# Two layers of attention and expert mixture: expert shares sent with the rows, keys in halves, steps reordered

## The edit

Layer 1's shares of the experts are computed round by round (GpSimd takes the differences, ScalarE the exponentials, GpSimd writes them into the row, which grows from 129 to 138 numbers); VectorE turns them into a weight for each row of an expert's window, and scales the expert's result before it is scattered. At the end VectorE only adds the two loaded results. Their places in memory, and the rows of a window, are numbered so that a partition's rows lie side by side. The replicated keys are sent in two halves, and the clearing of a region is moved to later rounds. The steps of the first block table are put between other steps of VectorE, one round earlier. The first layer's copied weights have four buffers and are copied one turn earlier. In layer 1 the gathered rows of batches 4 and 5 are scaled and added last in a round. The warm-up of TensorE before layer 1's experts has 44 products where it had 16.

```diff
-ROW = D + 1
+ROW = D + 10
 XLB = 3
+LATE = 6
...
-    m.w1b = sb("w1b", [P, 2, F0])
+    m.w1b = sb("w1b", [P, 4, F0])
...
+
+            def k_rows(L, first, end):
                 if L == 1:
                     sp.wait_ge(sem.kst_ok, 2)
                 for part, i in sorted((part, i) for i, part in enumerate(K_PART)):
                     sp.wait_ge(sem.k_split, 3 * L + part + 1)
-                    sp.dma_start(m.krep[16 * i:16 * i + 16, :, :, :].rearrange("r c b k -> r c (b k)"),
-                                 [m.kh, m.km, m.kl][part][:, :]).then_inc(sem.krep_in, 16)
+                    sp.dma_start(m.krep[16 * i:16 * i + 16, :, first:end, :].rearrange("r c b k -> r c (b k)"),
+                                 [m.kh, m.km, m.kl][part][:, S2 * first:S2 * end]).then_inc(sem.krep_in, 16)
 
...
-            k_rows(0)
+            k_rows(0, 0, B // 2)
...
             q_rows(0, 1)
+            k_rows(0, B // 2, B)
             load_x(2)
-            clear(0)
+            clear(0, 0)
+            clear(0, 1)
...
+                if i in (4, 5):
+                    clear(1, i - 4)
...
-                sp.dma_start(m.xb[:, 2 * e:2 * e + 2, :], xs1[bass.ds(row[e], CAP), :].rearrange("(h p) d -> p h d", p=P)).then_inc(window_in[e], 16)
+                sp.dma_start(m.xb[:, 2 * e:2 * e + 2, :], xs1[bass.ds(row[e], CAP), :].rearrange("(p h) d -> p h d", h=2)).then_inc(window_in[e], 16)
...
-                for k in (1, 0):
+                for k in range(2):
                     sp.dma_start(m.last[:, k, 4 * g:4 * g + 4, :],
-                                 ys1[k * TOK + 2 * g * S:k * TOK + 2 * (g + 1) * S, :].rearrange("(t p) d -> p t d", p=P)
+                                 ys1[k * TOK:(k + 1) * TOK, :].rearrange("(p t) d -> p t d", p=P)[:, 4 * g:4 * g + 4, :]
                                  ).then_inc(last_in[k][g], 16)
...
-                after_read("PG")
-                read["PG"] = (sem.own_ok, n + 1)
+                if n == SPLIT - 1:
+                    counts(0)
+                else:
+                    after_read("PG")
+                    read["PG"] = (sem.own_ok, n + 1)
...
-            warm_up(PA[0], 16)
+            warm_up(PA[0], 44)
...
+                def first_table(*parts):
+
+                    if done_ == SPLIT:
+                        for part in parts:
+                            table(0, part)
...
                     largest(0, done_)
+                    first_table(3)
                     chosen(0, done_)
+                    first_table(4)
                 if on(scored):
                     maximum(0, scored, 0)
+                first_table(5)
                 if on(done_):
                     one_hot(0, done_)
...
+                    counts_in(0)
                 if on(scored):
                     maximum(0, scored, 3)
                 if done_ == SPLIT:
-                    counts_in(0)
-                if done_ == SPLIT + 1:
                     blocks(0)
...
                 if i <= B:
                     newton(1, i)
-                if on(then_fresh):
+                late = then_fresh < LATE
+                if on(then_fresh) and not late:
                     add_scaled(then_fresh, 0)
                 if on(add):
                     rows_out(1, add)
                 if on(done_):
                     rank_sums(1, done_)
-                if on(then_fresh):
+                if on(then_fresh) and not late:
                     add_scaled(then_fresh, 1)
                 if on(done_):
                     slots(1, done_)
+                if on(fresh) and late:
+                    shifts(1, fresh)
+                if late:
+                    add_scaled(then_fresh, 0)
+                    add_scaled(then_fresh, 1)
                 if on(then_fresh):
                     fresh_moments(1, then_fresh)
-                if on(fresh):
+                if on(fresh) and not late:
                     shifts(1, fresh)
                 if on(then_fresh):
                     fresh_mean(1, then_fresh)
...
+            def row_shares(e):
+
+                dve.wait_ge(window_in[e], 16)
+                rows, g = m.xb[:, 2 * e:2 * e + 2, :], m.gs[:, e % 2, :]
+                then(dve.tensor_reduce(g, rows[:, :, D + 1:D + 1 + E1N], AX.X, ALU.add))
+                then(stt(g, g, 1e-9, rows[:, :, D + 1], ALU.mult, ALU.add))
+                then(tt(g, g, rows[:, :, D + 2], ALU.add))
+                then(dve.reciprocal(g, g))
+                then(tt(m.gw[:, 2 * e:2 * e + 2], rows[:, :, ROW - 1], g, ALU.mult))
...
+                if 0 < part < 10:
+                    need(at["table", part - 1])
...
             split_values(0, 1)
+            steps(0, [(iteration, None)], first=0, end=1)
             keys(1)
-            steps(0, [(iteration, None)], first=0, end=1)
...
             def weights_in(J):
 
+                if J in (0, NBH):
+                    dve.wait_ge(sem.table_ok, J // NBH + 1)
                 e = block_experts(mybir.EngineType.DVE, J, expert)
-                wait(dve, sem.bh_ps, J - 1)
-                copy(m.w1b[:, J % 2, :], m.w1_0[:, bass.ds(e * F0, F0)]).then_inc(sem.bw_ok, 1)
+                wait(dve, sem.bh_ps, J - 3)
+                copy(m.w1b[:, J % 4, :], m.w1_0[:, bass.ds(e * F0, F0)]).then_inc(sem.bw_ok, 1)
 
...
             for s in range(NB0 + 2):
-                if s in (0, NBH):
-                    dve.wait_ge(sem.table_ok, s // NBH + 1)
-                if s < NB0:
-                    weights_in(s)
+                if s == 0:
+                    weights_in(0)
+                if s + 1 < NB0:
+                    weights_in(s + 1)
                 if s >= 2:
...
-            gates(1, 0, 0)
-            gates(1, 0, 1)
             dve.wait_ge(sem.in_w1, 16 * (2 * E1N + 1))
+            row_shares(0)
             for e in range(E1N):
+                if e + 1 < E1N:
+                    row_shares(e + 1)
                 dve.wait_ge(sem.ey_ps, e + 1)
                 if e >= 4:
                     dve.wait_ge(back[1][e % 4], 32 * (e // 4))
+                y = m.yb[:, 2 * (e % 4):2 * (e % 4) + 2, :]
+                then(tt(y, [PJ, PG][e % 2][:, 0:S].rearrange("p (t d) -> p t d", t=2),
+                        m.b2_1[:, e * D:(e + 1) * D].unsqueeze(1).broadcast_to([P, 2, D]), ALU.add))
                 for t in range(2):
-                    i = tt(m.yb[:, 2 * (e % 4) + t, :], [PJ, PG][e % 2][:, t * P:(t + 1) * P], m.b2_1[:, e * D:(e + 1) * D], ALU.add)
+                    i = ts(y[:, t, :], y[:, t, :], m.gw[:, 2 * e + t:2 * e + t + 1], None, ALU.mult)
                 i.then_inc(sem.ey_ok, 1)
-            for b in range(B):
-                dve.wait_ge(last_in[0][b // 2], 16)
-                dve.wait_ge(sem.second_ok, b + 1)
-                add_result(1, b, 0).then_inc(sem.xo_ok, 1)
+            for g in range(B // 2):
+                for k in range(2):
+                    dve.wait_ge(last_in[k][g], 16)
+                    for b in (2 * g, 2 * g + 1):
+                        if k == 1:
+                            need(at["sum", b])
+                        x = m.x[:, 2 * b:2 * b + 2, :]
+                        i = tt(x, x, m.last[:, k, 2 * b:2 * b + 2, :], ALU.add)
+                        if k == 0:
+                            at["sum", b] = mark(i)
+                        else:
+                            i.then_inc(sem.xo_ok, 1)
...
+            def early_rows(L, b, k):
+                if b >= LATE:
+                    scale_rows(L, b, k)
+
+            def late_rows(L, b):
+                if b < LATE:
+                    scale_rows(L, b, 0)
+                    scale_rows(L, b, 1)
...
-                    return [(weights, 0, 0), (xnT, 2), (scale_rows, 4, 0), (weights, 0, 1), (q_high, 2), (weights, 0, 2), (q_middle, 2),
-                            (guess, None), (weights, 0, 3), (scale_rows, 4, 1), (maxima, 1), (sums, 0), (xlT, -1), (normal, 3)]
+                    return [(weights, 0, 0), (xnT, 2), (early_rows, 4, 0), (weights, 0, 1), (q_high, 2), (weights, 0, 2), (q_middle, 2),
+                            (guess, None), (weights, 0, 3), (early_rows, 4, 1), (maxima, 1), (sums, 0), (shares, -2), (xlT, -1), (normal, 3), (late_rows, 4)]
...
+            def shares(L, b):
+
+                act.wait_ge(sem.gap_ok, b + 1)
+                e = m.ee[:, b % 2, :, :]
+                fn(e, e, ACT.Exp).then_inc(sem.exp_ok, 1)
...
-            act.wait_ge(sem.weights_ok, 1)
-            for b in range(B):
-                act.wait_ge(last_in[1][b // 2], 16)
-                for t in range(2 * b, 2 * b + 2):
-                    i = fn(m.last[:, 1, t, :], m.last[:, 1, t, :], ACT.Copy, scale=m.wt[:, 1, t:t + 1])
-                i.then_inc(sem.scaled, 1)
...
+            def gaps(b):
+
+                pool.wait_ge(sem.top_ok, b + 1)
+                v = m.v8[:, 2 * b:2 * b + 2, :]
+                pool.tensor_tensor(m.ee[:, b % 2, :, :], v, v[:, :, 0:1].broadcast_to([P, QT, E1N]), ALU.subtract).then_inc(sem.gap_ok, 1)
+
```

(165 more changed lines are left out.)

38 lines of the change are left out of this document (13 added, 25 removed).

## The program it belongs to

```python
# x: (8, 256, 128), context: (8, 64, 128)
x = x + cross_attention_0(layernorm(x), context)      # 16 heads of 8
x = x + mixture_0(layernorm(x))                       # 16 experts of 256, best 2, relu
x = x + cross_attention_1(layernorm(x), context, masks)
# the last step: 8 experts of 512, best 2, 256 places for each expert
probs = softmax(xf @ Wg)
vals, idx = top_k(probs, 2)
w = vals / (sum(vals) + 1e-9)
for k in range(2):
    oh = one_hot(idx[:, k], E)
    pos = cumsum(oh, axis=0) - 1 + counts
    keep = (oh == 1) & (pos < CAPACITY)
    counts = counts + sum(keep, axis=0)
    combine = combine + w[:, k][:, None] * keep
for e in range(E):
    h = gelu(xf @ W1[e] + b1[e])
    out = out + combine[:, e][:, None] * (h @ W2[e] + b2[e])
```

## Where the time went without the edit

| what | value |
|---|---|
| time, median of 3 runs | 368.96 us (368.55 to 370.1) |
| profiled execution, its own time | 366.05 us |
| its span | 364.2 us |
| TensorE matmuls busy | 268.0 us (74%) |
| VectorE busy | 226.0 us (62%) |
| ScalarE busy | 188.3 us (52%) |
| GpSimd busy | 148.1 us (41%) |
| mean granted TensorE clock, 284 to 304 us | 0.72 |
| TensorE busy in 284 to 304 us | 7.81 us |
| TensorE busy in 340 to 364 us | 0.00 us |

### One profiled run, no edit

One profiled execution on the slowest core, in us unless ns is written; L12 is line 12 of the kernel. 1 busy time (PEld: TensorE's weight loads), 2 busy tenths in 40 slices (PEclk: granted clock), 3 DMA queues, 4 the chain that ended last, 5 costly groups with the idle time before them and its releaser, 6 DMA issues.

```text
span 364.2 us, 7630 instructions
## 1 busy us (share of the span) xinstructions
PE 268.0 (74%) x2133; PEld 199.5 (55%) x2149; DVE 226.0 (62%) x898; ACT 188.3 (52%) x525; POOL 148.1 (41%) x178
## 2 busy tenths in 40 slices
PE   7368878888759988788999758788887365999100
PEld 3235555455537787667888535566664223899000
DVE  7758678888874576568767736999887530111060
ACT  3436756565435755555677445777655112564050
POOL 6430005544437302425740077245555760254460
PEclk9966999999978999999999996999999776999755
DMA  7756785664933333815544316444463114011291
GB/s 183 105 78 173 216 239 168 187 189 132 281 113 91 108 96 96 167 53 164 146 122 122 96 48 206 123 118 132 137 175 102 45 53 116 16 36 36 83 249 43
DMA packets 70136, 45.91 MB, mean 126 GB/s; under 512 B 8528, under 2 KB 66512, under 8 KB 70096
## 3 DMA queue, kind: packets, MB, share of 16 engines
q1 hardware_dynamic: 65280, 37.22, 37.9%
q0 software_dynamic: 3680, 7.56, 7.3%
q10 hardware_dynamic: 1136, 0.66, 1.0%
HBM read 21.92 MB, written 15.62 MB: 103 GB/s over the span
## 4 chain that ended last, share of the span: by engine, by line
PE 42%; DVE 19%; DMA 13%; issue 10%; ACT 5%; SPq 5%; POOL 3%; DVEq 1%; ACTq 0%; POOLq 0%
PE ps L813 8%; PE ps L822 7%; PE ps L890 4%; DVE mx L1018 4%; SPq L434 4%; DMA qst<-ql 4%; PE ps L899 3%; PE ps L678 2%; DMA krep<-kl 2%; PE ps L625 2%; PE ps L803 2%; PE ps L686 2%; PE ps L606 2%; PE ps L663 2%; DVE x L1026 2%
## 5 line engine op out<-in xcount | busy, mean ns | idle before, releaser
L1821 POOL DMA_INDIRECT xs<-xl,slot x32 | 31.5, 984 | 73.8 <-DVE slot L1183 66.5
L1741 ACT ACTIVATE oT<-ps,b 128x128 f32<-128x128 f32 x124 | 38.7, 363 | 24.3 <-PE ps L813 23.8
L1849 POOL DMA_INDIRECT hT<-ys,yrow x32 | 32.6, 1017 | 40.1 <-issue 31.2
L1655 ACT ACTIVATE pT<-ps 128x512 f32<-128x512 f32 x64 | 37.6, 592 | 20.5 <-PE ps L664 19.8
L1018 DVE TENSOR_REDUCE mx<-ps 128x8 bf16<-128x512 f32 x64 | 43.2, 684 | 6.9 <-PE ps L625 6.6
L813 PE MATMUL ps<-xbT,w1b 128*128 128x128 f32 x248 | 40.0, 284 | 7.6 <-ACT xbT L1594 4.2
L822 PE MATMUL ps<-w,oT 128*128 x248 | 40.1, 284 | 1.1 <-issue 0.3
L813 PEld LDWEIGHTS ps<-xbT,w1b 128*128 128x128 f32 x248 | 32.7, 192 | 13.2 <-ACT xbT L1594 6.3
L1838 POOL DMA_INDIRECT xs<-xl,slot x32 | 32.2, 1006 | 12.6 <-issue 8.1
L822 PEld LDWEIGHTS ps<-w,oT 128*128 128x128 f32 x248 | 32.5, 191 | 4.2 <-issue 3.7
L1469 DVE TENSOR_TENSOR yb<-ps,b 128x128 f32<-128x128 f32 x62 | 18.0, 291 | 24.4 <-PE ps L822 21.6
(11 more groups left out here) (242 smaller groups left out, 623.0 us busy)
## 6 DMA issues: line engine op xcount, KB each, us to landing
w<-in_L_ffn_W SPq DMA_DIRECT2D x24, 256.0 KB
xb<-xs SPq DMA_DIRECT2D x62, 64.0 KB, 2.1
ys<-yb SPq DMA_DIRECT2D x14, 256.0 KB, 2.4
qst<-qh SPq DMA_DIRECT2D x45, 64.0 KB, 2.4
xs<-hT SPq DMA_DIRECT2D x4, 512.0 KB, 5.5
w<-in_L_ffn_W SPq DMA_DIRECT2D x16, 128.0 KB
ys<-hT SPq DMA_DIRECT2D x4, 512.0 KB
w<-ys SPq DMA_DIRECT2D x8, 256.0 KB, 5.3
```

What stands on the lines that cost most here:

```text
L1655: fn(m.pT[:, 2 * u:2 * u + 2, :].rearrange("p c q -> p (c q)"), PT_[u % 2][:], ACT.Exp, scale=SCALE).then_inc(sem.pT_ok, 1)
L1741: i = fn(m.h0[:, J % 2, g * P:(g + 1) * P], [PT_[0], PT_[1], PO][J % 3][:, g * P:(g + 1) * P], ACT.Relu, bias=m.b1_0[:, bass.ds(e, 1), g])
L1821: pool.indirect_dma_start(xs0[b // SPLIT], bass.IndirectOffsetOnAxis(ap=m.slot[:, 2 * b + t, k:k + 1], axis=0), m.xl[:, b % XLB, 0, t, 0:D ...
L1849: pool.indirect_dma_start(m.yl[:, b % 4, k, t, :], None, ys0[b // SPLIT], bass.IndirectOffsetOnAxis(ap=m.yrow[:, 2 * b + t, k:k + 1], axis=0),
```

## Expected

Bounds: transfer and gather waits at the start and layer 1's head, VectorE in attention rounds, the serial tail. Terms 2 + 3 + 2 + 6 + 3 + 1 - 2.4 gave some 14.6 us, taken as 12.5: 356.5 us, range 350.5 to 362.5.

## Timing with the edit

New time over old: 0.9478, so faster.

The changed kernel takes 348.96 us (median of 10 runs, 347.45 to 350.8), the kernel before 368.27 us (10 runs): a ratio of 0.9478 with a 95% interval of 0.9449 to 0.9508, 19.3 us less. The two traces, with spans of 364.2 and 347.0 us, hold 17.2 us of it; the traced execution of before lay 2.2 us under its median.

| event | before, us | after, us | difference so far |
|---|---|---|---|
| first normalised rows of layer 0 for the experts | 46.22 | 47.60 | +1.4 |
| fifth of these | 87.32 | 86.45 | -0.9 |
| first product of the expert turns | 113.1 | 106.5 | -6.6 |
| last product at that line | 202.4 | 189.9 | -12.5 |
| first maximum of layer 1 | 205.50 | 193.02 | -12.5 |

What follows compares the result with a forecast made beforehand.

Steps and rivals of the forecast that it cites:

- The tail: At the end, ScalarE's 0.70 us and GpSimd's addition go, and last loads come in fewer, longer pieces: 3 us gained.
- First weights: Layer 0's expert turns: copying weights two blocks ahead gains only 2 us of 13.2 us of weight-load waits.
- First table: VectorE's table steps and waits fill 3.8 us; spread between other operations they cost about 1: 3 us gained.
- Late rows: Layer 1's first round is computed while gathered rows travel; the next starts about 6 us earlier, with no later wait.
- Keys in halves: At the start, the keys' first half lands about a third earlier; some meets other waits: 2 us gained.
- Shares: GpSimd's chain behind layer 1's last normalised rows loses 2 us; scaling expert rows adds about 0.4 behind the last expert.
- the strongest way to a slower kernel: GpSimd and ScalarE wait for each other in layer 1; 2 us lost in each of eight rounds gives about 372 us.
- Warm-up: Longer TensorE warm-up before layer 1's experts: 1 us gained, since GpSimd still leaves TensorE idle after it.

## Review

### Why the prediction was too small

The direction was right, and the time of 356.5 us too high by 7.5; the measured 348.96 lies below the range. The main cause of the measured outcome is a group of three gains: GpSimd's closing drain brought out of the end, the weights of layer 0's experts copied a turn earlier, and the first block table taken out of the end of a round. Undone one at a time in the changed kernel (the drain by a late GpSimd instruction that brings it back), they cost 6.8, 6.8 and 5.3 us by the medians, and 6.3, 5.9 and 4.1 by the ratios, each with a margin of two to three us: 16 to 19 of the 19.3. In the two traces their stretches give 6.0, 5.9 and 5.7 of 17.2 us. The forecast had 8 us for the steps in them.

- **The tail, forecast as 3 us from ScalarE's scaling, GpSimd's addition and longer loads.** Here a whole term was missing. The forecast took GpSimd's addition for one link in a chain of operations, and counted only the link. But GpSimd's program ends with a drain that ends 9.2 us after its last operation, and before, this addition was that operation: the drain lasted until 363.92 us, the stores were done at 357.8. With one fill of 0.10 us put at GpSimd's end, the changed kernel took 355.77 us; with only the additions moved to VectorE, the kernel before took 360.57 in place of 367.28. What the forecast did count came to 1 us. From the issue of the loads to the last addition it was 12.8 us and is 11.8: the loads, in longer pieces, took a median of 6.9 us to land, not 5.3, and VectorE makes its last ten additions behind them. The hint was there: the chain of waits of before ended with an addition at 355.9 us, in a span of 364.2.
- **First weights, forecast as 2 us.** The step that failed reads: weight loads waited "6.3 for the transposed rows and little for the copied weights". These loads wait for three semaphores, and the profile put 6.3 us down to another of them and left most of the rest unnamed. But in that trace 21 of 23 of these waits ended 0.06 to 0.08 us after a copy of weights. With the copies put back in their own turn and in two buffers, and nothing else, the idle time before these loads went from 2.4 back to 13.2 us, and the kernel took 355.71 us. VectorE has other steps in most turns, and a copy that stands behind them in order is late; with a turn's lead, and buffers for it, the waits go.
- **First table, forecast as 3 us of 3.8.** Its steps fill 3.8 us of the chain of before. The mechanism was right, the size too small: with the table put back at the end of a round the kernel took 354.3 us, and the turns started 5.0 us later. The forecast took the table's steps out of VectorE's round, but the change also uses the table one round earlier, so that its reading by TensorE and VectorE left the last round too. These two were not timed apart.
- **Late rows, the gathered rows of batches 4 and 5 scaled and added last in a round, forecast as 6 us.** The first half was right: 5.8 us in the first round. "I find no later wait that takes it back" was wrong: in the second round VectorE stood 3.05 us for rows that ScalarE now scales last, ten microseconds after the last of their gathers began. With the old order alone the kernel took 350.84 us: 1.9 us are left, 2.4 in the traces. This term was too high by over 3 us, and so hid part of what the others had too low.
- **Keys in halves, forecast as 2 us.** The first products of scores came 0.8 us earlier (22.8 against 23.6), and by the fifth batch's normalised rows in layer 0 they were 0.9 us ahead, with the clearing moved too. Not tried alone.
- **Shares, forecast as 2.4 us lost.** The mechanism was right, the loss 3.4 us up to the last scatter, of which 1.7 is GpSimd's coming late to the last rows, still busy scattering older ones. Scaling the experts' rows cost 0.5 us between the last product and the landed results (7.4 us against 6.9). ScalarE did wait for GpSimd's differences, 8.0 us in two waits, but from the second to the fifth batch's rows it was 27.1 us against 26.7, so the rounds did not grow by the 2 us each that the forecast named as the strongest way to a slower kernel.
- **Warm-up, forecast as 1 us.** From the first transposed rows to the last product it was 32.06 us before and 31.24 after, 0.8 less.
- **The sum.** It was cut from 14.6 to 12.5 because "gains in a row seldom add up". The three main ones did: the kernel was 6.6 us ahead at the start of the turns, 12.5 at their end and at layer 1's first maximum, and the drain's 6.0 came on top at the end. Of the late rows' 5.8 us only 2.5 were left a round later.

In the two traces all adds up to 17.2 us. The other 2 us between the medians are not assigned to a stage. The keys, the clearing, the shares, the numbering of rows and places and the warm-up were not timed alone; their sizes are read from the two traces.

### What to carry to other kernels

Look at what lies between the last store and the end of the span before pricing a tail: an engine's closing drain can set the end, and then the last instruction of that engine, however small, can cost as much as the drain sticks out behind the last store (7.2 us for the one fill here). When a wait is for several semaphores, the engine named is a suspect only; look in the trace which of the producers ended just before each wait did. A step put last in a round is paid by whoever needs it first in the next, so count the second round as well as the first.

### What the hardware showed that was not expected

GpSimd's closing drain ended 9.2 us after GpSimd's last operation in the traces of all seven kernels: at 363.92 after 354.68 before, at 340.50 after 331.27 in the changed kernel, at 350.61 after 341.38 with the late fill, at 350.04 after 340.81 with the additions moved to VectorE. It did not matter whether that operation was an addition, a fill or an indirect scatter. The other closing drains took 7 ns on SyncE, 0.5 to 1.3 us on ScalarE, 0.7 to 1.1 on VectorE and 2.2 on TensorE. The 9.2 us are no fixed price of a drain: where the program opens, each engine has one too, and it took 7 to 10 ns on four engines and 0.19 us on GpSimd, behind its first fills. What GpSimd does in the closing one, and whether a program without indirect transfers has it, was not tried. The Trainium skill, page "VectorE: DVE Perf Modes", section "The DRAIN you can't avoid", gives some 12 ns for the boilerplate drains on all five engines. Four of the opening drains here are of that size; of the closing ones only SyncE's is, and whether the page means those is not shown.

TensorE's clock fell again behind a warm-up of 44 products. The windows of the changed kernel (stretch, its length, TensorE busy, granted clock, DMA share, GB/s) show the half level (1.2 GHz), then the full one (2.4 GHz), then a mean between them from 294.5 us on:

```profile
282.00:285.00 3.00, 3.00 (x9) 0.50 0.14 47
285.00:288.00 3.00, 3.00 (x15) 0.99 0.14 47
...
291.00:293.00 2.00, 0.79 (x4) 1.00 0.23 49
293.00:294.50 1.50, 0.41 (x2) 1.00 0.92 256
294.50:297.00 2.50, 2.25 (x7) 0.66 0.88 247
297.00:299.00 2.00, 1.53 (x6) 0.57 0.04 15
```

The warm-up had ended at 291.8 us, 2.1 before the first transposed rows, and from 291.0 to 294.5 us, ahead of the stretch with the lower mean, TensorE was busy for 1.2 us. The first eight products still took 3.28 us.
